# Two-layer attention and expert kernel: the scores of the next batch one pair of heads ahead of the shifted scores, and a reordered opening of each turn

## The edit

TensorE: the `XNS` transposes come first in a turn, then the half of the output projection that needs only the first pair group of heads (`attn_out(0)`), then the transposes of the maxima, then `attn_out(1)`. Both token tiles now accumulate in one bank side by side. The two score steps of pair 0 stand around `shifted(0)`, ahead of `shifted(1)`, and in the loop those of pair pr + 1 stand beside `shifted(pr + 2)`; the last step of the loop has no scores. The router's transposes of layer 2 come after pair 3 and its logits after pair 5, where they came after 6 and 7.

VectorE: the routed rows are normed and, in layer 2, the statistics of the second norm are taken before the first score is read, where they stood between the scores. The turns of the weighted values (`turn_group`) stand later among the scores, and the router's logits are read before the last score and not after the maxima. GpSimd: the splits of queries and keys come ahead of the adding of biases. ScalarE: the router's input of layer 2 is copied after pair 4, where it was after pair 7.

```diff
--- before.py
+++ after.py
@@ -690,6 +690,16 @@
                 if lr is not None:
                     k = routed(lr, y.n)
                     rstd(1, v_lnr, 5 * k + 5)
+                if lp == 2:
+                    rstd(0, v_lnp, nln(lp, z.n) + 11)
+                if la is not None:
+                    pool.wait_ge(a_split, 2 * q.n + 1)
+                    nc.gpsimd.tensor_tensor(QKFLAT, QKFLAT, QKP[0], ALU.subtract).then_inc(g_split, 1)
+                if la == 0 and not (isinstance(t.n, int) and t.n < 0):
+                    maxima_mask()
+                if la is not None:
+                    pool.wait_ge(a_split, 2 * q.n + 2)
+                    nc.gpsimd.tensor_tensor(QKP[2], QKFLAT, QKP[1], ALU.subtract).then_inc(g_split, 1)
                 if lp == 0:
                     add_output_bias(z, lp)
                 if la in (1, 2):
@@ -698,16 +708,6 @@
                     pool.wait_ge(v_res, t.n)
                     xv = Xall[:, bass.ts(y.batch(2), TT), :]
                     nc.gpsimd.tensor_tensor(xv, xv, UALL[:, bass.ts(y.batch(2), TT), :], ALU.add).then_inc(g_base, 1)
-                if la is not None:
-                    pool.wait_ge(a_split, 2 * q.n + 1)
-                    nc.gpsimd.tensor_tensor(QKFLAT, QKFLAT, QKP[0], ALU.subtract).then_inc(g_split, 1)
-                if la == 0 and not (isinstance(t.n, int) and t.n < 0):
-                    maxima_mask()
-                if la is not None:
-                    pool.wait_ge(a_split, 2 * q.n + 2)
-                    nc.gpsimd.tensor_tensor(QKP[2], QKFLAT, QKP[1], ALU.subtract).then_inc(g_split, 1)
-                if lp == 2:
-                    rstd(0, v_lnp, nln(lp, z.n) + 11)
                 if la == 0:
                     wait(pool, p_st, 8 * (q.n - 1))
                     alone(pool)
@@ -873,7 +873,7 @@
                             high_parts()
                         if pr == 2 and la is not None:
                             middle_parts()
-                        if lr is not None and pr == (3 if lr == 0 else 7):
+                        if lr is not None and pr == (3 if lr == 0 else 4):
                             router_input(routed(lr, t.n - 1), lr)
                 elif lr is not None:
                     router_input(routed(lr, t.n - 1), lr)
@@ -1151,6 +1151,12 @@
                             norm_apply(st, 0, UALL[:, bass.ts(z.batch(lp), TT), :], prepared_rows, a, prepared, None)
                             normed_rows = lambda a: UALL[:, z.batch(lp) * TT + a, :]
 
+                def read_logits():
+
+                    dve.wait_ge(p_log, k + 1)
+                    nc.vector.tensor_copy(LOG[:, bass.ts(y.batch(lr), TT), :],
+                                          PM[:, 0:TT * NE].rearrange("p (a e) -> p a e", a=TT)).then_inc(v_log, 1)
+
                 def score(hp, a):
 
                     if ls is None:
@@ -1174,47 +1180,42 @@
 
                 if t.phase and t.n == NB - 1:
                     expert_out_0(NE - 1, (2, 3))
-                score(0, 0)
                 if lr is not None:
                     kept = XN[b % 2]
                     wait(dve, (s_rows1 if lr == 0 else s_rows2)[b % 2], 16 * (b // 2))
-                    norm_apply(rn, 1, kept, routed_rows, 0, powers, v_xr)
-                score(0, 1)
-                if lr is not None:
-                    norm_apply(rn, 1, kept, routed_rows, 1, powers, v_xr)
-                score(1, 0)
-                if lc is not None:
-                    turn_group(0)
-                score(1, 1)
-                score(2, 0)
-                score(2, 1)
-                score(3, 0)
-                if lc is not None:
-                    turn_group(1)
-                score(3, 1)
-                if lc is not None:
-                    h = Steps(dve, v_ot, HEAD_STEPS * t.n + 2)
-                    invert(h)
-                score(4, 0)
-                if lc is not None:
-                    scale(h)
+                    for a in range(TT):
+                        norm_apply(rn, 1, kept, routed_rows, a, powers, v_xr)
                 if lp == 2:
                     rows = normed_rows
                     st = Steps(dve, v_lnp, nln(lp, z.n) + 6)
                     st.settle()
-                    norm_stats(st, 0, rows, 0)
+                    for a in range(TT):
+                        norm_stats(st, 0, rows, a)
+                    norm_spread(st, 0)
+                score(0, 0)
+                score(0, 1)
+                score(1, 0)
+                score(1, 1)
+                score(2, 0)
+                if lc is not None:
+                    turn_group(0)
+                score(2, 1)
+                score(3, 0)
+                score(3, 1)
+                score(4, 0)
+                if lc is not None:
+                    turn_group(1)
+                    h = Steps(dve, v_ot, HEAD_STEPS * t.n + 2)
+                    invert(h)
+                    scale(h)
                 score(4, 1)
                 if lc is not None:
                     turn_back(h, t, 0)
-                if lp == 2:
-                    norm_stats(st, 0, rows, 1)
                 score(5, 0)
+                score(5, 1)
+                score(6, 0)
                 if lc is not None:
                     turn_group(2)
-                if lp == 2:
-                    norm_spread(st, 0)
-                score(5, 1)
-                score(6, 0)
                 if lp == 2:
                     dve.wait_ge(p_a, 4 * (z.n - 1) + 1)
                     norm_apply(st, 0, XNS, rows, 0, powers + 1, v_xn)
@@ -1224,12 +1225,12 @@
                 score(7, 0)
                 if lc is not None:
                     turn_group(3)
+                if lr is not None and ls is not None:
+                    read_logits()
                 score(7, 1)
+                if lr is not None and ls is None:
+                    read_logits()
                 negmax_and_last_heads()
-                if lr is not None:
-                    dve.wait_ge(p_log, k + 1)
-                    nc.vector.tensor_copy(LOG[:, bass.ts(y.batch(lr), TT), :],
-                                          PM[:, 0:TT * NE].rearrange("p (a e) -> p a e", a=TT)).then_inc(v_log, 1)
                 if la is not None:
                     dve.wait_ge(p_a, 4 * q.n + 4)
                     wait(dve, p_pv, QUADS * (q.n - 1))
@@ -1539,6 +1540,29 @@
                 z, q, y = t.next(3), t.next(2), t.next(-1)
                 before = t.done(2) + 16 * t.done(1)
                 projected = None if la is None else 3 * q.n
+                if la is not None:
+                    if isinstance(q.n, int) and q.n % NB == 0 and q.n < 2 * NB:
+                        pe.wait_ge(s_w[la], 80)
+                    pe.wait_ge(v_xn, q.n + 1)
+
+                    wait(pe, v_bank, before if isinstance(q.n, int) and q.n % NB == 0 and q.n < 2 * NB else before - 1)
+                    wait(pe, a_bank, projected)
+                    alone(pe)
+                    for ct in range(CT):
+                        for a in range(TT):
+                            ins = nc.tensor.transpose(PS[0][:, ct * T + a * P:ct * T + (a + 1) * P], XNS[:, a, ct * P:(ct + 1) * P], ident)
+                    ins.then_inc(p_a, 1)
+                def attn_out(i):
+
+                    pe.wait_ge(v_ot, HEAD_STEPS * (t.n - 1) + 5 * (i + 1))
+                    for a in range(TT):
+                        ins = mm(PM[:, a * C:(a + 1) * C], OT[:, i, a * P:(a + 1) * P], WO[lo % 2][:, i, :],
+                                 start=(i == 0 and a == 0), stop=(i == PAIRS - 1), skip_group_check=True)
+                    return ins
+
+                if lo is not None:
+                    wait(pe, v_log, routed_before(t))
+                    attn_out(0)
                 if lc is not None:
                     pe.wait_ge(v_nm, 6 * (t.n + 1))
                     alone(pe)
@@ -1546,46 +1570,31 @@
                         ins = nc.tensor.transpose(nm_bf[:, a * P:(a + 1) * P],
                                                   NMP[:, a, :, :].rearrange("p i h -> p (i h)"), identb)
                     ins.then_inc(p_nm, 1)
-                if la is not None:
-                    if isinstance(q.n, int) and q.n % NB == 0 and q.n < 2 * NB:
-                        pe.wait_ge(s_w[la], 80)
-                    pe.wait_ge(v_xn, q.n + 1)
-
-                    wait(pe, v_bank, before if isinstance(q.n, int) and q.n % NB == 0 and q.n < 2 * NB else before - 1)
-                    wait(pe, a_bank, projected)
-                    alone(pe)
-                    for ct in range(CT):
-                        for a in range(TT):
-                            ins = nc.tensor.transpose(PS[0][:, ct * T + a * P:ct * T + (a + 1) * P], XNS[:, a, ct * P:(ct + 1) * P], ident)
-                    ins.then_inc(p_a, 1)
                 if lo is not None:
-                    wait(pe, v_log, routed_before(t))
-                    pe.wait_ge(v_ot, HEAD_STEPS * t.n)
```

(50 more changed lines are left out.)

## What the kernel has to compute

```python
x = x + xattn0(layernorm(x), ctx, ctx, mask)       # softmax(q k^T / 4), 16 heads of 16
x = x + ffn0(layernorm(x))                         # 8 experts, each takes its top 64 tokens of a batch
x = x + xattn1(layernorm(x), ctx, ctx)             # scores + decay: -time_decay * |i - j|
h = x + self_attention(layer_norm(x, ln1))         # layer 2
return h + moe(layer_norm(h, ln2))                 # top 2 of 8 experts
```

## Baseline

| what | value |
|---|---|
| time, median of 3 runs | 1261.94 us (1261.63 to 1263.83) |
| the profiled execution's own time | 1263.43 us |
| its span in the profile | 1261.2 us |
| TensorE matmul busy | 1081.6 us (86%) |
| VectorE busy | 606.8 us (48%) |
| ScalarE busy | 416.8 us (33%) |
| GpSimd busy | 404.6 us (32%) |
| chain that ended last | PE 66%, DVE 18%, issue 7%, ACT 3%, DMA 3% |

### Profiler output for the unedited kernel

One profiled execution on the slowest core, in us unless ns is written; L12 is line 12 of the kernel. 1 busy time (PEld: TensorE's weight loads), 2 busy tenths in 40 slices (PEclk: granted clock), 3 DMA queues, 4 the chain that ended last, 5 costly groups with the idle time before them and its releaser, 6 DMA issues.

```text
span 1261.2 us, 18537 instructions
## 1 busy us (share of the span) xinstructions
PE 1081.6 (86%) x6594; PEld 731.2 (58%) x6616; DVE 606.8 (48%) x2176; ACT 416.8 (33%) x576; POOL 404.6 (32%) x352
## 2 busy tenths in 40 slices
PE   3689998846999999989999999888888279999995
PEld 3355555423666688846666666555654136666665
DVE  4577887654000001277777776788875711111111
ACT  2154433322222211424443344554454032222220
POOL 5244432005044444432111222333220151344433
PEclk9699999876999999979999999999998589999998
DMA  6834454242144433363444332334444031433421
GB/s 178 194 90 117 130 133 124 91 137 68 46 136 155 143 125 105 111 174 86 110 105 107 86 78 76 77 119 129 124 111 151 25 100 61 148 127 119 133 82 39
DMA packets 94640, 140.29 MB, mean 111 GB/s; under 512 B 17560, under 2 KB 74719, under 8 KB 94548
## 3 DMA queue, kind: packets, MB, share of 16 engines
q1 hardware_dynamic: 85332, 114.52, 31.9%
q0 software_dynamic: 9216, 24.58, 6.2%
HBM read 103.41 MB, written 35.66 MB: 110 GB/s over the span
## 4 chain that ended last, share of the span: by engine, by line
PE 66%; DVE 18%; issue 7%; ACT 3%; DMA 3%; POOL 1%; SPq 1%; POOLq 0%; DVEq 0%; ACTq 0%
PE PTT L1676 18%; PE PS L1691 8%; PE PO L1533 7%; PE PS L1474 6%; DVE JUNK L1169 5%; PE PTT L1518 4%; PE PM L1691 4%; PE PO L1691 4%; PE PS L1497 3%; PE PM L1566 3%; DVE MX L1164 2%; DVE YALL L1047 2%; ACT XINT L870 2%; PE PS L1482 2%; PE PTT L1523 2%
## 5 line engine op out<-in xcount | busy, mean ns | idle before, releaser
L870 ACT ACTIVATE XINT<-PTT 128x1024 f32<-128x1024 f32 x192 | 192.2, 1025 | 113.3 <-PE PTT L1518 78.1
L1676 PE MATMUL PTT<-YALL,WREG 128*128 128x512 f32 (+1 forms) x576 | 225.8, 551 | 3.7 <-issue 2.9
L1497 PE MATMUL PS<-STK 96*128 96x256 bf16 x768 | 143.1, 287 | 51.9 <-DVE MX L1169 26.7
L1676 PEld LDWEIGHTS PTT<-YALL,WREG 128*128 128x128 f32 x576 | 110.3, 192 | 110.8 <-issue 106.9
L649 POOL TENSOR_TENSOR RSTD<-VE,POWH 128x2 f32<-128x2 f32 x48 | 34.4, 716 | 388.3 <-DVE VE L1010 388.0
L1518 PE MATMUL PTT<-STK 99*128 99x256 bf16 (+1 forms) x768 | 137.4, 276 | 21.4 <-ACT XINT L870 11.6
L1497 PEld LDWEIGHTS PS<-STK 96*128 96x128 bf16 x768 | 56.4, 99 | 136.2 <-DVE MX L1169 60.7
L1691 PE MATMUL PS<-WREG,STK 128*128 128x256 f32 x512 | 113.0, 379 | 0.0
L1169 DVE CUSTOM_DVE_ANT_0 JUNK<-PS,XINT 128x256 bf16<-128x256 f32 x256 | 94.5, 418 | 33.0 <-PE PS L1497 31.6
L1169 DVE CUSTOM_DVE_ANT_0 JUNK<-PS,YALL 128x256 bf16<-128x256 f32 x256 | 94.0, 418 | 30.1 <-issue 21.2
L1691 PEld LDWEIGHTS PS<-WREG,STK 128*128 128x128 f32 x512 | 97.3, 190 | 18.3 <-issue 5.7
(11 more groups left out here) (195 smaller groups left out, 1614.2 us busy)
## 6 DMA issues: line engine op xcount, KB each, us to landing
WREG<-in_w SPq DMA_DIRECT2D x32, 1024.0 KB, 6.1
query_key_parts<-QKP SPq DMA_DIRECT2D x24, 768.0 KB, 3.7
STK<-query_key_parts SPq DMA_DIRECT2D x96, 192.0 KB, 3.5
STK<-query_key_parts SPq DMA_DIRECT2D x96, 128.0 KB, 3.5
STK<-query_key_parts SPq DMA_DIRECT2D x96, 64.0 KB, 3.7
YALL<-in_ctxT SPq DMA_DIRECT2D x16, 256.0 KB, 4.5
WQKV<-in_wqkv SPq DMA_DIRECT2D x3, 768.0 KB, 5.4
Xall<-in_x SPq DMA_DIRECT2D x8, 256.0 KB, 6.7
```

Source lines behind the costliest of these rows:

```text
L870: nc.scalar.activation(PT[pr % 4].rearrange("p h a t -> p (h a t)"), PTT[pr % 2][:, :, :].rearrange("p h k -> p (h k)"), ACT.Exp).then_inc ...
L1497: ins = mm(bk[:, h * T:(h + 1) * T], QS[q.par][0:KSTK, 2 * hp + h, a * P:(a + 1) * P], KS[q.par][0:KSTK, 2 * hp + h, :], start=True, stop= ...
L1676: ins = mm(PTT[k % 4 // 2][:, k % 2, 0:cols.stop - cols.start], W1[par][:, c, f * P:(f + 1) * P], ZT[par][:, c, cols], start=(c == 0), sto ...
```

## Forecast, written ahead of the run

The prediction took TensorE to set the pace, with only its idle time removable. Gains of 12 us at the openings and 20 us at the score banks sum to 32 us: 1262 - 32 = 1230 us, between 1214 and 1250.

## Measured

Run time stayed within half a per cent, up by 0.49%.

| | kernel before | changed kernel |
|---|---|---|
| median | 1263.83 us (1261.63 to 1264.39, 5 runs) | 1270.6 us (1266.48 to 1271.95, 5 runs) |
| profiled execution, its span | 1263.43 us, 1261.2 us | 1271.95 us, 1269.7 us |
| TensorE busy | 1081.6 us | 1095.8 us |
| mean granted clock | 0.942 | 0.932 |

The ratio to the kernel before is 1.0049, with a 95% interval of 1.0032 to 1.0067: the change made the kernel slower by half a per cent. The mean granted clock of TensorE in the changed kernel was 0.931 to 0.933 in its five runs; in thirteen runs of the kernel before, taken later, it was 0.941 to 0.945.

What follows compares the result with a forecast made beforehand.

Steps and rivals of the forecast that it cites:

- The opening gains 12 us of the 14.3 us waited for the maxima: At each turn's opening, row transposes and half the output projection ahead of the maxima fill TensorE's wait: 12 of 14.3 us gained.
- Scores one pair ahead take back half of the 40 us waited for score banks: Ahead of the scores, VectorE gets its first bank some 3 us earlier in a turn: 20 of some 40 us gained.
- Waits for the exponentials stay: In layer 2, TensorE's waits for the exponentials, 9.8 us, were to stay, with no gain counted.
- the norms ahead of the first read hold the first bank: Layers 0 and 2: TensorE waits about 2 us in each of 16 turns, ending near 1275 us; chance of slower 0.11.

## Review

### Why the prediction was wrong

Predicted were 1230 us, between 1214 and 1250, and faster; measured were 1270.6 us, 0.49% slower than before.

**The main cause: TensorE's clock fell to half behind bunched waits in layer 2.** VectorE does a turn group, the inversion and the scaling in one piece, and TensorE then waits, in most turns, 0.92 to 1.21 us and 0.53 us ahead of two scores close to each other. Behind the pair of 0.99 and 0.53 us its granted clock is at 0.50, the 1.2 GHz level, for about 10 us; behind the pair of 1.21 and 0.54 us at the end of the layer for about 7 us. Between VectorE's third and last adding of the value bias in layer 2, an event that stands once in each turn, the same matmuls took 96.42 us busy where they took 89.12 us before (clock 0.91 against 0.98), and a lead of 5.3 us became a lag of 0.8 us. Two runs show that this is the cause in that stretch. With the inversion, the scaling and the turn back each put between two reads in layer 2, and nothing else altered, the clock there was 1.00, the stretch took 97.30 us where the changed kernel's takes 108.80, and the kernel took 1254.98 us, 0.7% faster than before (interval 0.42% to 0.98%). With useless matmuls put into these waits, which free no bank, the clock there was 1.00 as well, the stretch took 100.50 us and the kernel 1260.61 us. About 3 us of what each gains on the changed kernel stand ahead of layer 2, where the kernels do the same, and are no effect of these edits. In the sum over the whole span TensorE's busy time rose by 14.2 us (1081.6 to 1095.8) and the span by 8.5 us: the time without work fell by 5.7 us, and the half clock took more than that. (The trace before lacks the records of 22 of 6616 matmuls, by an estimate from its mean of 0.164 us about 4 us, so both differences are some 4 us smaller in truth.) The prediction had no term for the clock.

**"The opening gains 12 us of the 14.3 us waited for the maxima": right as a wait.** The wait fell to 2.3 us, and a turn of layer 0 from 27.25 to 26.5 us. But the term was too large as time. The kernel with the new opening, norms and helpers' places but the old order of scores took 1258.53 us, 5.6 us less than before and not 12; 2.6 us of a lead of 5.2 us were gone there between the last experts and the first turn of layer 1, 2.8 us went between the last value addition of layer 2 and the routing count (58.98 against 56.17 us), and its granted clock was 0.937 in the trace and not 0.942.

**"Scores one pair ahead take back half of the 40 us waited for score banks": wrong, and the step in which the sign turned.** The sum counted 20 us saved; these waits rose from 40.5 us to 55.2 us (34.6 + 20.6). VectorE did get its banks earlier (in one group of its reads the time waited for TensorE's scores fell from 31.6 to 21.5 us), but it works in order: it now reaches the turn of the weighted values sooner than TensorE has weighed them, and stands idle ahead of it for 106.5 us in sum, 57.3 us before. Not all of that comes from the order of the scores, as with the new opening and the old order it is 85.9 us. Idle time was moved from one wait of VectorE to another and nothing was gained by it: the new order of the scores put into the kernel before by itself made turns of layer 0 and layer 1 longer by 0.2 to 0.5 us. What turned the sign is the grouping that came with the new order: the inversion and the scaling behind such a turn made TensorE's wait one piece. With them spread out in layer 2 the waits for banks still sum to 45.6 us (34.7 + 10.9), so the 20 us are not saved there either, but the kernel is faster than before.

**"Waits for the exponentials stay": wrong, in the change's favour.** They fell from 11.6 to 3.3 us over the whole span, and in layer 2 from 9.8 to 1.1 us. With the new opening and the old order of the scores they are 15.5 us, so it is the new order that took them away.

**The rival named, "the norms ahead of the first read hold the first bank": there, but smaller, and not what decided.** It counted 2 us in each of 16 turns and ended near 1275 us, close to the 1270.6 us measured, but that is luck. With the norms moved and the old order of scores the longest wait for a bank in layer 2 was 0.6 us. With the scores ahead as well VectorE is still at the norm when the first scores are there, and TensorE waits 0.76 to 0.83 us for a bank early in four turns of layer 2. The kernel with the spread work keeps these waits and is the fastest of all.

**What stays open.** Which pair of waits is followed by half clock is not shown. The changed kernel has pairs of 0.94 and 0.53 us, 0.99 and 0.53 us, and 0.92 and 0.53 us in other turns of layer 2 with the clock at 1.00 behind them, and one half-clock stretch, near 866 to 869 us, stands behind a single wait of 0.83 us.

Of the 4.1 us lost between layers 0 and 1, 2.7 us went between the last experts and the first full turn of layer 1, where TensorE waited 3.98 us for its first score bank and 1.90 us before. That comes with the new opening, norms and helpers' places and not with the order of the scores, as with the old order put back TensorE waited 3.95 us there. VectorE stood idle there for GpSimd's power for 7.4 us (6.1 before) and then 2.0 us for a DMA (not at all before); which of the moved parts makes it so, no run isolated.

Another 7.0 us went in the last turns of layer 2 and the router. The changed kernel is at half clock there for some 20 us ahead of the routing (near 941 to 947, 965 to 971 and 979 to 985 us), the kernel before for 7 us near 963 to 969 us, and it has a wait of 1.89 us for the row of maxima followed by one of 1.86 us for a bank. This part, from the last value addition to the routing count, takes 56.2 us before, 59.0 us with the new opening alone, 60.9 us with the scores ahead alone, 63.2 us with both and 62.3 us with the spread work, so both halves of the change take part in it and the spreading does not mend it.

### What to carry to other kernels

Handing VectorE its first scores earlier gained nothing here, as its next in-order wait stayed where it was: look at what the engine that is handed its data sooner will wait for next. Judge waits of TensorE by how they bunch and not only by their sum, since in the changed kernel two waits of 0.99 and 0.53 us together were followed by 10 us at half clock, and with these waits spread or filled no part of the stretch was. It is no sure sign: other such pairs were followed by none, and a single wait of 0.83 us by 3 us. Compare the busy time of the same matmuls in the same stretch before and after: if it rises, the clock and not the schedule is the first suspect.

### What the runs showed of the hardware that was not expected

Thirteen matmuls of 128 x 128 of no use, added to each of six turns, made the kernel faster than the changed one (1260.61 against 1270.6 us). Bunched waits are not always followed by a fall: the changed kernel ran its first three turns of layer 2 at a clock of 1.00 (a turn took 24.5 to 27.0 us), two of them with the same pair of waits,

```profile
818.74 0.39 PE L1498 MATMUL PS<-STK 96*128 96x256 bf16 x2 [0.99 <-DVE MX L1170]
819.67 0.39 PE L1498 MATMUL PS<-STK 96*128 96x256 bf16 x2 [0.53 <-DVE MX L1170]
```

and fell in the next turn, which then took 28.8 us. VectorE's norm of the two token tiles of 256 columns, 0.73 us where it is shortest, took 3.68 us in the kernel before at 537 us, while GpSimd worked on two elementwise operations of 1.26 and 2.11 us; no run tests whether the one caused the other.
